# Layernorm's inverse root on VectorE by a bit-pattern guess and three Newton steps, in place of logarithm and exponential on ScalarE

**Profiler page.** How to read it: one execution, slowest core, us unless ns; L and a number is a source line. 1 busy time by engine, 2 the same in 40 slices (tenths; PEclk the granted TensorE clock), 3 DMA queues, 4 the chain that set the end, 5 groups by cost and what they waited for, 6 DMA issues and landing times.

```text
span 3311.7 us, 44291 instructions; the slowest of 8 cores (3288.1 to 3311.7 us)
## 1 busy us (share of the span) xinstructions
PE 2265.7 (68%) x13590; PEld 1141.7 (34%) x13764; DVE 1317.5 (40%) x2774; ACT 966.0 (29%) x1956; POOL 591.2 (18%) x489
## 2 busy tenths in 40 slices
PE   2344323344237797978878788697898889797978
PEld 1111111111123443534434343342444445353544
DVE  2232322222216535353453434435354454546351
ACT  1220111111124333333343333323333333434321
POOL 4651232222400011020100101001020101111112
PEclk9986766666667798989999898798999999999999
DMA  6718432222641174462616354161542515151524
GB/s 159 154 47 139 80 63 60 63 67 67 122 111 41 49 177 91 141 137 94 161 50 188 74 147 120 41 195 57 183 130 84 164 61 178 55 192 46 185 75 136
DMA packets 125659, 363.03 MB, mean 110 GB/s; under 512 B 20774, under 2 KB 40742, under 8 KB 123192
## 3 DMA queue, kind: packets, MB, share of 16 engines
q1 hardware_dynamic: 101240, 241.57, 24.2%
q0 software_dynamic: 24192, 118.61, 17.0%
HBM read 344.29 MB, written 96.31 MB: 133 GB/s over the span
## 4 chain that ended last, share of the span: by engine, by line
PE 49%; DMA 15%; issue 10%; DVE 9%; ACT 7%; DVEq 6%; POOL 3%; SPq 1%; ACTq 0%; POOLq 0%; another core or an unknown queue 0%
PE pg L1189 20%; PE pg L1202 8%; DMA arow<-orows 6%; PE pa L1057 3%; PE pv L1143 3%; PE pt L1130 3%; DMA wqkvb<-xs 3%; PE pa L1158 2%; POOL wob L870 2%; DVEq L1474 2%; PE pa L1093 2%; PE pa L1119 2%; DVE hT L1535 2%; DMA rs<-mid_sp 2%; DMA xTb<-xT_sp 2%
## 5 line engine op out<-in xcount | busy, mean ns | idle before, releaser
L1189 PE MATMUL pg<-hT,w1r 128*128 128x384 bf16 (+1 forms) x4224 | 696.6, 327 | 19.7 <-DMA w1r<-w1b_sp 10.5
L1189 PEld LDWEIGHTS pg<-hT,w1r 128*128 128x128 bf16 x4224 | 411.6, 98 | 304.2 <-issue 34.2
L1202 PE MATMUL pg<-w2s,ms 128*128 128x512 bf16 (+1 forms) x1567 | 467.9, 405 | 15.3 <-DVE ms L1544 8.6
L1320 ACT ACTIVATE pr<-pa,ng 128x640 bf16<-128x640 f32 (+4 forms) x304 | 229.4, 755 | 623.1 <-DVE ng L1465 599.1
L1544 DVE SCALAR_TENSOR_TENSOR ms<-pg,b1b,gl 128x384 bf16<-128x384 f32 (+1 forms) x264 | 163.3, 618 | 531.5 <-PE pg L1189 521.1
L1057 PE MATMUL pa<-Aw,xnT 128*128 128x512 bf16 x349 | 120.9, 508 | 315.6 <-DMA arow<-orows 315.4
L1465 DVE TENSOR_REDUCE ng<-pa 128x1 f32<-128x640 f32 (+4 forms) x304 | 234.5, 771 | 192.2 <-PE pa L1122 189.8
L1340 ACT ACTIVATE gl<-pg,b1b 128x384 bf16<-128x384 f32 (+1 forms) x264 | 153.6, 582 | 528.2 <-PE pg L1189 528.0
L954 POOL TENSOR_TENSOR rs<-rs,b2b 128x512 f32<-128x512 f32 (+1 forms) x76 | 96.5, 1273 | 1016.9 <-DMA rs<-mid_sp 1015.9
L1093 PE MATMUL pa<-xTb,wqkvb 128*128 128x384 bf16 (+2 forms) x928 | 169.0, 329 | 121.6 <-DMA xTb<-xT_sp 91.2
L1143 PE MATMUL pv<-pT,vring 128*64 128x128 bf16 (+1 forms) x1408 | 148.1, 240 | 88.2 <-DVE pT L1484 80.1
(11 more groups left out here) (136 smaller groups left out, 2718.4 us busy)
## 6 DMA issues: line engine op xcount, KB each, us to landing
w1r<-w1b_sp SPq DMA_DIRECT2D x264, 512.0 KB, 3.9
w1b_sp<-w POOLq DMA_DIRECT2D x14, 1536.0 KB, 17.0
wqkvb<-xs SPq DMA_DIRECT2D x36, 512.0 KB, 4.2
mid_sp<-xin POOLq DMA_DIRECT2D x72, 256.0 KB, 2.6
rs<-mid_sp SPq DMA_DIRECT2D x72, 256.0 KB
x2r<-xs SPq DMA_DIRECT2D x22, 512.0 KB, 6.6
xTb<-xT_sp SPq DMA_DIRECT2D x26, 384.0 KB, 5.5
x_sp<-x2r POOLq DMA_DIRECT2D x18, 512.0 KB, 3.1
```

What stands on the lines that cost most here:

```text
L1189: mm = t.matmul(pg[:, 512 * q:512 * q + w], w1r[n % RW1][:, 1024 * q + 128 * c:1024 * q + 128 * c + 128], hT[:, 388 * c + c0:388 * c + c0 ...
L1202: mm = t.matmul(pg[0:X.m, 512 * hf:512 * hf + 512], ms[:, 388 * j + q0:388 * j + q0 + X.m], w2s[:, DIM * j + 512 * hf:DIM * j + 512 * hf + ...
L1320: sc.activation(out=pr[n % 3][0:m, 0:w], in_=ps[0:m, 0:w], func=AF.Exp, bias=ng[0:m, n % 4:n % 4 + 1], accum_out=ng[0:m, 4 + n % 4:5 + n % ...
```

**Starting point.**

- time, median of 3: 3320.47 us (3307.71 to 3505.01)
- the profiled execution: 3313.24 us, span 3311.7 us
- spans of the 8 cores: 3288.1 to 3311.7 us
- mean granted TensorE clock: 0.868 to 0.874
- PE busy: 2265.7 us (68%)
- PEld busy: 1141.7 us (34%)
- DVE busy: 1317.5 us (40%), 2774 instructions
- ACT busy: 966.0 us (29%), 1956 instructions
- POOL busy: 591.2 us (18%)
- chain that ended last, by engine: PE 49%, DMA 15%, issue 10%, DVE 9%, ACT 7%, DVEq 6%, POOL 3%

**Reference program.**

```python
def _layer(x, wqkv, qs, ksc, wo, lg, lb, w1, b1, w2, b2):
    h = shift_token(x)                       # second half of the features from the token before
    q, k, v = jnp.split(h @ wqkv, 3, axis=-1)   # 8 heads of 64
    q, k = rotary_xpos(l2norm(q) * qs, l2norm(k) * ksc)
    o = local_attention(q, k, v)             # window 512: this block and the one before
    x = x + o @ wo
    h = shift_token(x)
    mu = h.mean(-1, keepdims=True)
    var = h.var(-1, keepdims=True)
    h = (h - mu) / jnp.sqrt(var + 1e-05) * lg + lb
    h = h @ w1 + b1
    a, g = jnp.split(h, 2, axis=-1)          # 2730 each
    h = a * jax.nn.gelu(g, approximate=False)
    return x + h @ w2 + b2
...
x = x + attn(_layernorm(x))
x = x + ffn(_layernorm(x))                   # two of the layers above
```

**Patch.** In steps `l1` and `ln` of the two FFN layers VectorE computes the inverse root itself. It adds epsilon to the variance, makes a guess from the number's bit pattern (its int32 value times -0.5 plus a constant, stored as int32), and refines it with three Newton steps of three operations each; all operands are one column, 128 x 1 float32, and a drain stands ahead of each operation but the first of a run. ScalarE's two activations (Ln with epsilon as bias, Exp with scale -0.5) go away for these 38 tiles, and with them the semaphores `h_ln` and `h_rstd`; `h_stat` now counts at the end of the last Newton step. The 36 + 22 tiles of the outer block keep the old way. The statistics of the changed tiles use columns 12 to 24 of `bst`.

```diff
--- before.py
+++ after.py
@@ -9,6 +9,7 @@
 
 F32 = mybir.dt.float32
 BF16 = mybir.dt.bfloat16
+I32 = mybir.dt.int32
 AF = mybir.ActivationFunctionType
 AX = mybir.AxisListType.X
 bfloat16 = ml_dtypes.bfloat16
@@ -591,6 +592,7 @@
         sta = sbt("sta", [128, 16], F32)
         bst = sbt("bst", [128, 24], F32)
         phc = sbt("phc", [128, 1], F32)
+        nwt = sbt("nwt", [128, 4], F32)
         wqkv = sbt("wqkvb", [128, 12288], BF16)
         wo = sbt("wob", [128, 4096], BF16)
         xr = [wqkv.bitcast(F32)[:, 1024 * k:1024 * k + 1024] for k in range(6)]
@@ -700,7 +702,7 @@
         s_ph = sem("phase")
         s_kd, s_rnd = sem("k_done"), sem("rn_done")
         s_mx, s_nrm, s_av = sem("s_max"), sem("s_norm"), sem("av_done")
-        s_lst, s_lln, s_lrs, s_lap = (sem(nm) for nm in ("h_stat", "h_ln", "h_rstd", "h_apply"))
+        s_lst, s_lap = sem("h_stat"), sem("h_apply")
         s_rad0, s_rad, s_xc = sem("rs_b2"), sem("rs_add"), sem("x1_cast")
 
         def slot_a(a):
@@ -1229,7 +1231,7 @@
             for s in STEPS:
                 k, i, n, l = s.kind, s.i, s.n, s.l
                 ps, a = slot_a(s.a)
-                if gelu_set and k in ("kr", "S", "l1"):
+                if gelu_set and k in ("kr", "S"):
                     sc.preload_act_table_set("natural_log_exp_and_others")
                     gelu_set = False
                 if not gelu_set and k == "w1":
@@ -1328,10 +1330,6 @@
                         sc.wait_ge(full_v if which else s_av, no)
                     pick = lambda tt: tt.rearrange("p (j q) -> p j q", q=128)[:, 0:X.nk, 0:X.m]
                     sc.copy(out=pick(pT[0]), in_=pick(ptb)).then_inc(free_t, 1)
-                elif k == "l1":
-                    m = TILES[i].m
-                    sc.wait_ge(s_lst, i + 1)
-                    rstd(sta[:, 4 * (i % 4):4 * (i % 4) + 4], m, s_lln, i + 1, s_lrs)
                 elif k == "w1":
                     w = GN[s.g]
                     sc.wait_ge(full_b[0], s.b0 + 1)
@@ -1358,6 +1356,30 @@
 
 
         def vector_program(v):
+            def root(y, x, a, b, done):
+
+                v.tensor_scalar(out=y.bitcast(I32), in0=x.bitcast(I32), scalar1=-0.5, scalar2=1597463007.0,
+                                op0=OP.mult, op1=OP.add)
+                for turn in range(3):
+                    v.drain()
+                    v.scalar_tensor_tensor(out=a, in0=y, scalar=-0.5, in1=x, op0=OP.mult, op1=OP.mult)
+                    v.drain()
+                    v.tensor_tensor(out=b, in0=a, in1=y, op=OP.mult)
+                    v.drain()
+                    last = v.scalar_tensor_tensor(out=y, in0=b, scalar=1.5, in1=y, op0=OP.add, op1=OP.mult)
+                last.then_inc(done, 1)
+
+            def root_stats(first, second, st, done, m):
+
+                v.bn_stats(out=bst[0:m, 12:18], in_=first)
+                v.bn_stats(out=bst[0:m, 18:24], in_=second)
+                v.drain()
+                v.bn_aggr(out=st[0:m, 0:2], in_=bst[0:m, 12:24].rearrange("p (k s) -> p k s", k=2))
+                v.drain()
+                v.tensor_scalar(out=nwt[0:m, 0:1], in0=st[0:m, 1:2], scalar1=EPS, scalar2=None, op0=OP.add)
+                v.drain()
+                root(st[0:m, 3:4], nwt[0:m, 0:1], nwt[0:m, 1:2], nwt[0:m, 2:3], done)
+
             def stats(first, second, st, done, m=128):
 
                 v.bn_stats(out=bst[0:m, 0:6], in_=first)
@@ -1515,11 +1537,11 @@
                         v.wait_ge(s_lst, i)
                     if i >= 4:
                         v.wait_ge(s_lap, i - 3)
-                    stats(xin[i % 2][0:m, 0:512], xin[i % 2][0:m, 512:1024], sta[:, 4 * (i % 4):4 * (i % 4) + 4],
-                          s_lst, m)
+                    root_stats(xin[i % 2][0:m, 0:512], xin[i % 2][0:m, 512:1024],
+                               sta[:, 4 * (i % 4):4 * (i % 4) + 4], s_lst, m)
                 elif k == "ln":
                     m, st = TILES[i].m, sta[:, 4 * (i % 4):4 * (i % 4) + 4]
-                    v.wait_ge(s_lrs, i + 1)
+                    v.wait_ge(s_lst, i + 1)
                     if i > 0:
                         old = BY["l2", i - 1].a
                         v.wait_ge(full_a[old % 2], old // 2 + 1)
```

**Forecast.** Interior tiles were taken as bound by VectorE's order of work. 60 us there plus 8 us in the tails made 68 us on 3313 us, less a little for swallowed delays: 3376 us, between 3342 and 3402 us.

**Effect.** Slower: a run takes 3.4% more time than it did.

| | before | after |
|---|---|---|
| time, median | 3317.09 us | 3426.7 us (3423.13 to 3432.28) |
| spans of the 8 cores | 3288.1 to 3311.7 us | 3400.2 to 3421.6 us |
| mean granted TensorE clock | 0.868 to 0.874 | 0.853 to 0.857 |
| VectorE busy | 1317.5 us, 2774 instructions | 1384.5 us, 3192 instructions |
| ScalarE busy | 966.0 us | 949.6 us |

The ratio is 1.0342, with a 95% interval of 1.0309 to 1.0374: slower, by 110 us, where 3376 us with 3402 us as the upper end had been forecast. One of the four executions of the kernel before took 3505.01 us, in a slower state in which some cores show a lower granted clock, and all ratios here compare the fast executions alone.

A forecast was written before the change was run, and what follows sets the result against it.

The forecast's parts named there:

- the sign: Whole kernel: slower, 3376 us against 3313 us profiled; within 2% given 0.56, slower by over 2% 0.43, faster 0.01.
- the place: Loss mostly at the 26 interior layernorm tiles, 60 us, against about 8 us at the 12 tail tiles.
- the clock: TensorE's granted clock might rise a little with added gaps; with shorter arithmetic and ScalarE's release in tails, about 3305 us.
- The cost of one operation: On VectorE, 0.21 us for each of eleven dependent one-column operations, estimated from the reciprocal: 2.3 us per tile.
- All of it on the chain: At 26 interior tiles VectorE's order of work binds, so its added 2.3 us is paid in full: 60 us.
- ScalarE's part gives nothing between attention units: At interior tiles the logarithm and exponential are off the chain, their result wanted a slot later; removing them gains nothing.
- The tails: Twelve tiles: rotary work 2.3 us later, 1.71 us ScalarE idle offsets it; about 0.6 us left, about 8 us in all.
- The few us taken off for delays swallowed by transfers: Whole kernel: a little subtracted from the 68 us sum for delays swallowed by transfers, giving 3376 us.
- the delay might count several times by order alone: Follow-up experiments' rival, inner tiles: a 2.7 us delay costs 4.7 us whatever makes it; B parts 110 us; no chance given.

**Why the prediction was wrong.**

The forecast was a loss of 63 us, at 3376 us. The kernel took 3426.7 us, 1.0342 of before, with the sign and the place right and the size about half.

**Main cause of the outcome.** VectorE's eleven one-column operations for each of 26 inner tiles stand on the chain in full, 2.64 us for each tile, 69 us in all, and the wait that they make for TensorE (3.5 us in the median instead of 0.9) drops its granted clock for the matmuls that follow, from 1.00 to 0.50 in the tile looked at. In the stages that hold the second FFN matmul the mean clock fell from 0.918 to 0.875. Those stages and the start of the FFN part grew by 113 us together; less the 69 us, 44 us are left, and the traces show them as time of the matmuls themselves. In the eleven stages with the second FFN matmul TensorE had the same number of matmuls and was busy 926 us instead of 882, 44 us more; its idle time rose from 221 to 279 us, which is about VectorE's share. With TensorE's wait filled by repeated matmuls the same stages got 32 us shorter and their clock went back to 0.917, though there was more to compute; and three large groups of matmuls whose number was unchanged (second FFN, attention transposes, attention output) took 31 us less than in the kernel after, in the median over the cores.

**The step that failed: the clock.** The prediction named the clock only as something that might rise with TensorE's added gaps, on the other side, and in the sum it stood at nothing. It has the opposite sign here and was worth about 44 us. The wait at an inner tile went from 0.91 us to 3.85 us in the tile looked at, and the five matmuls behind it from 0.44 to 0.71 us. The trace of before held the hint: the same matmul groups appear at 0.44 us in one unit and at 0.71 us ten us later, in a stage with a mean clock of 0.86, so the stage was already losing its clock with waits of 0.91 and 2.07 us in it, and a change that lengthens one of them has to be charged for it.

**The cost of one operation: sized nearly right.** Forecast: 0.21 us each, 2.3 us for eleven, 60 us for 26 tiles. Measured: 0.235 us from start to start, 2.64 us net, 69 us. The reciprocal on one column was a good stand-in, since every one-column operation took 0.15 to 0.16 us, whatever it computed. The Trainium skill, page "VectorE: DVE Perf Modes", section "Rules for kernel authors", says of chained VectorE operations to minimize their count; the traces agree, with 69 us for 26 x 11 operations that each work on 128 numbers.

**All of it on the chain: right.** The chain after runs through the Newton steps, then the same copy and the same TensorE matmuls as before. With the operations added and ScalarE's root kept as it was, the kernel took 1.0327 of before, the same as the change.

**ScalarE's part gives nothing between attention units: right.** The same run shows it: 109.9 us for a stage with the two activations, 110.0 without.

**The tails, the stretches of projections between a group's last residual add and its first gelu: the size near by luck, the reason not.** Forecast: 0.6 us of delay for each, 2.3 us of VectorE less 1.71 us that the rotary product had waited for ScalarE anyway, 8 us for twelve. Measured: 12.8 us, but TensorE's idle time in them hardly rose (98 us before, 99 after), and its busy time rose from 267 to 279 us for the same matmuls, at a mean granted clock of 0.885 instead of 0.913. Here too it is the clock; why it fell in the tails is not shown. That ScalarE's release would pay back part of the delay is not borne out with three Newton steps: a tail took 31.3 us with the activations kept and 31.5 us with them gone. With one Newton step it took 29.8 us, below the 30.4 us of before; that the release gains this is likely, but no run separates it.

**The few us taken off for delays swallowed by transfers: not seen.** In the stages with the second FFN matmul TensorE's idle time rose by 58 us for 61 us of added VectorE time, so at most 3 us went that way there.

**That the delay might count several times by order alone: not so.** In the kernel before, a delay of 2.1 us for each inner tile made by TensorE itself, at the same place, cost 2.2 us and left the clock at 0.921. In the kernel after with the wait filled, the stages took 6.5 us more than before, for 5.5 us of VectorE's operations.

**What to carry to other kernels.**

Count a move between engines by what it adds to the engine that the chain runs through, and count operations, not elements: eleven dependent one-column operations cost VectorE more (2.6 us) than the statistics of a 128 x 1024 tile with two passes (1.4 us). Then charge the wait that the move makes for TensorE a second time: look at the windows' granted clock on both sides of such a wait, and price the matmuls behind it at the lower level. Here that term was about 44 us against 69 us of direct cost. Afterwards compare TensorE's busy time, and not only its idle time, over a part in which the number of matmuls did not change.

**What the runs showed that I had not expected.**

- Adding work to TensorE made the kernel faster: 3406.4 us with useless matmuls at 26 places where it would mostly have waited, 3426.7 us without.
- After one wait of 3.85 us TensorE ran at a clock of 0.50, and still at 0.57 over a stretch of 12 us that began 8.7 us later, while it was busy for 10.46 us of it.
- A wait of only 2.1 us (one Newton step) kept the mean clock of the stages with the second FFN matmul at 0.892, between the 0.875 of the full root and the 0.918 of before, and brought 35 of the 44 us of longer matmuls.
- A dependent VectorE operation on one column with a drain ahead of it comes every 0.235 us, also where it reads and writes int32; in 5 of 38 tiles of the slowest core some 0.4 us of issue time came on top (from the start of the aggregation to VectorE's next other work it took 2.59 to 3.09 us).
